# Issuing the load of the next x stripe ahead of the projections of the current one

**Profiler page.** One profiled execution on the slowest core, in us unless ns is written; L12 is line 12 of the kernel. 1 busy time (PEld: TensorE's weight loads), 2 busy tenths in 40 slices (PEclk: granted clock), 3 DMA queues, 4 the chain that ended last, 5 costly groups with the idle time before them and its releaser, 6 DMA issues.

```text
span 4765.2 us, 57440 instructions; the slowest of 8 cores (4736.1 to 4765.2 us)
## 1 busy us (share of the span) xinstructions
PE 3583.1 (75%) x19049; PEld 1211.8 (25%) x19264; DVE 1536.4 (32%) x2006; ACT 2267.7 (48%) x2127; POOL 193.6 (4%) x344
## 2 busy tenths in 40 slices
PE   4346469676888788878887888788878887888765
PEld 2122224121222222222222222222222222222222
DVE  2233234112423252424242424242414231524243
ACT  0000000786555655575557555755565557555600
POOL 0001000000000000000000000000000000000000
PEclk9667679998999998999999999999989999999987
DMA  8754532212332233223322332233223422342143
GB/s 164 152 132 115 130 101 69 86 54 78 91 89 80 85 93 85 81 89 91 85 80 88 92 87 80 86 90 91 80 80 81 101 80 85 88 96 78 55 92 78
DMA packets 746247, 433.76 MB, mean 91 GB/s; under 512 B 679269, under 2 KB 695781, under 8 KB 728553
## 3 DMA queue, kind: packets, MB, share of 16 engines
q1 hardware_dynamic: 706714, 237.12, 20.2%
q0 software_dynamic: 39248, 192.96, 13.9%
HBM read 377.59 MB, written 77.59 MB: 96 GB/s over the span
## 4 chain that ended last, share of the span: by engine, by line
PE 56%; ACT 13%; DVE 13%; DMA 9%; issue 6%; POOL 1%; DVEq 0%; ACTq 0%; SPq 0%; POOLq 0%
ACT es_sb L803 11%; PE ps_o L813 10%; PE ps_s L790 9%; PE ps_d L825 6%; PE ps_w L703 5%; PE ps_w L659 5%; PE ps_g L703 5%; PE ps_g L659 4%; PE psq L312 3%; ACT h_sb L677 2%; PE psq L414 2%; DMA xnat<-x 2%; PE psv L339 2%; DVE r_sb L856 2%; DMA wcast<-w 2%
## 5 line engine op out<-in xcount | busy, mean ns | idle before, releaser
L803 ACT ACTIVATE es_sb<-ps_s 128x1024 bf16<-128x1024 f32 x2048 | 2095.4, 1023 | 1319.5 <-PE ps_s L790 1164.3
L813 PE MATMUL ps_o<-es_sb,v_sb 128*64 128x512 bf16 x4096 | 859.0, 409 | 378.3 <-ACT es_sb L803 317.1
L790 PE MATMUL ps_s<-q_sb,k_sb 64*128 64x512 bf16 x4096 | 818.5, 402 | 109.3 <-DMA q_sb<-q_scr 88.4
L825 PE MATMUL ps_d<-es_sb,ones 128*64 128x512 bf16 x4096 | 839.7, 393 | 0.0
L813 PEld LDWEIGHTS ps_o<-es_sb,v_sb 128*64 128x64 bf16 x4096 | 257.5, 107 | 1027.8 <-issue 1025.0
L790 PEld LDWEIGHTS ps_s<-q_sb,k_sb 64*128 64x128 bf16 x4096 | 192.8, 93 | 976.3 <-issue 976.3
L803 ACT ACT_TABLE_LOAD x15 | 19.2, 1283 | 883.3 <-PE ps_s L790 882.7
L854 DVE COPY dD_sb<-ps_d 128x512 f32<-128x512 f32 x64 | 44.3, 692 | 856.8 <-PE ps_d L825 854.7
L703 PE MATMUL ps_w<-h_sb,w_sb 128*128 128x512 bf16 x993 | 254.1, 406 | 81.8 <-ACT h_sb L677 77.2
L659 PE MATMUL ps_w<-h1b_sb,w_sb 128*128 128x512 bf16 x986 | 256.4, 406 | 66.9 <-DVE h1b_sb L593 54.4
L266 PE MATMUL pst<-id_f,xnat 128*128 128x128 f32 x256 | 67.7, 426 | 287.7 <-DMA xnat<-x 230.9
(11 more groups left out here) (93 smaller groups left out, 2403.3 us busy)
## 6 DMA issues: line engine op xcount, KB each, us to landing
k_sb<-k_scr POOLq DMA_DIRECT2D x64, 1024.0 KB, 5.3
v_sb<-v_scr POOLq DMA_DIRECT2D x64, 1024.0 KB, 7.5
w_sb<-w_scr SPq DMA_DIRECT2D x256, 256.0 KB, 3.3
w_sb<-w_scr SPq DMA_DIRECT2D x128, 512.0 KB, 4.8
xnat<-x SPq DMA_DIRECT2D x8, 2048.0 KB, 12.3
xt_f<-xtf_b SPq DMA_DIRECT2D x64, 256.0 KB, 2.0
w_scr<-wcast SPq DMA_DIRECT2D x64, 256.0 KB, 3.7
wo_sb<-wo_scr SPq DMA_DIRECT2D x64, 256.0 KB, 3.8
```

The costliest lines, as they stand in the source:

```text
L790: fn = lambda e, p=p, b=b, kc=kc, hh=hh: e.matmul(ps_s[kc % 2][:, hh * 512:(hh + 1) * 512], k_sb[b][hh * 64:(hh + 1) * 64, kc * 128:(kc + ...
L803: "act", lambda e, kc=kc, esb=esb: e.activation(es_sb[esb][:], ps_s[kc % 2][:], AF.Exp, scale=SCALE))
L813: tr.op("pe", lambda e, b=b, kc=kc, esb=esb, hh=hh: e.matmul(ps_o[hh * 64:(hh + 1) * 64, :], v_sb[b][:, kc * 128 + hh * 64: kc * 128 + (hh ...
L825: fn = lambda e, kc=kc, esb=esb, hh=hh: e.matmul(ps_d[hh * 64:(hh + 1) * 64, :], ones64[:], es_sb[esb][:, hh * 512:(hh + 1) * 512], start= ...
```

**Old kernel.**

| what | value |
|---|---|
| time, median of two runs | 4761.34 us (4761.13 to 4761.55) |
| the profiled execution: its time, its span | 4766.7 us, 4765.2 us (slowest core, core 4) |
| spans of the eight cores | 4736.1 to 4765.2 us |
| busy share of the span: TensorE, ScalarE, VectorE | 75%, 48%, 32% |
| mean busy share of the DMA engines, first five slices of 119 us | tenths 8, 7, 5, 4, 5 |
| TensorE's idle time before the transposes, ended by the x load | 230.9 us over eight stripes |
| x load, 2 MB, issue to landing | median 12.3 us (10.3 to 19.0) |

**Computes.**

```python
q, k, v = split(x @ Wq + bq), split(x @ Wk + bk), split(x @ Wv + bv)
pattern = einsum('bhid,bhjd->bhij', k, q) / 8
prob    = softmax(pattern, axis=-2)
out     = einsum('bhis,bhid->bhsd', prob, v)
x = layernorm(x + concat(out) @ Wo + bo)
x = layernorm(x + gelu(x @ w1 + b1) @ w2 + b2)
```

**Patch.** The x load leaves `emit_transposes` and becomes a function of its own, which is called ahead of `emit_qv` of the stripe before and of the three jobs behind that. In SyncE's list the load of a stripe now stands before the q store and three jobs instead of behind them. The buffers, the waits and all other orders stay as they were.

```diff
-            def emit_transposes(stp):
+            v_xld_l = [0] * (NST + 1)
+
+            def emit_xload(stp):
                 buf = stp % 2
                 tr.wait("sp", pe, stripe_pe_done[buf])
-                v_xld = 0
                 if "L" in sparts:
-                    v_xld = tr.op("sp", lambda e, stp=stp, b=buf: e.dma_start(
+                    v_xld_l[stp] = tr.op("sp", lambda e, stp=stp, b=buf: e.dma_start(
                         bass.AP(xnat[b], 0, [[4 * E, 128], [E, 4], [1, E]]),
                         bass.AP(x_d.tensor, stp * 512 * E,
                                 [[E, 128], [128 * E, 4], [1, E]])),
                         sem=f"s_x{buf}", n=16)
-                tr.wait("pe", f"s_x{buf}", v_xld)
+
+            def emit_transposes(stp):
+                buf = stp % 2
+                tr.wait("pe", f"s_x{buf}", v_xld_l[stp])
                 for ec in range(NEC if "T" in sparts else 0):
...
             for stp in range(nst_eff + 1):
+                if stp < nst_eff:
+                    emit_xload(stp)
                 if stp >= 1:
                     emit_qv(stp - 1)
                     for _ in range(3):
```

**Effect.** Faster: a run takes 1.7% less time than it did.

With the change the kernel took 4681.24 us (median) against 4772.04 us for the kernel before on the same chip. The ratio on record is not that of these medians: it is 0.9834, interval 0.9797 to 0.9871. On 4761.34 us that is a gain of 79 us, between 61 and 97. The comparison leaves out executions in which the cores of one die ran at a lower granted clock, but one of them, of 4730.19 us, is among the seven that it used. The other six took 4680.0 us in the mean, against 4766.3 us for the kernel before: a ratio of 0.9819 and a gain of 86 us, which is also what the traces show.

What follows compares the result with a forecast made beforehand. It took each first-phase stripe as bound by one serial path: projections, three weight jobs, x load, transposes. Gains of 75 (middle stripes), 13 (last) and 12 us (second) sum to 100 us, giving 4660 us, range 4642 to 4688.

Steps and rivals of the forecast that it cites:

- the load leaves the path, the jobs stay on it: First phase, each stripe: load lands during projections; three jobs remain, third copy waits behind them; about 16 us instead of 31.
- the middle and the last stripes: First phase: gain of 15 us in each of five middle stripes, 75 us together, and about 13 us in the last.
- the held-back store: Store of `xtf_b` behind the three jobs on SyncE's queue: 2.0 us, plus an estimated half microsecond for issue and wakeup.
- I count 12 us: Second stripe's gain: 21 us by the same count, lowered to 12 because its load shares busy DMA engines with large casts.
- The delay of the jobs: Second stripe: the moved load, which took 18.45 us before, shares busy DMA engines with the first large casts and delays them.
- The strongest case against: Every stripe: earlier load slows casts and job writes, held-back stores land late; half of each gain remains, about 4710 us.
- the second phase only shifted: Second phase, after the stripes: it should only shift, with no gain of its own in the 100 us sum.

**Why the prediction was right in its mechanism and too high in its sum.**

**The main cause.** The kernel got faster by 1.7% (ratio 0.9834, interval 0.9797 to 0.9871) because a 2 MB load, which stood between the weight jobs and the transposes of each stripe, now lands while TensorE still projects the stripe before. With that alone, the transposes held back until the casts of the three weight jobs had landed, the kernel stood at 0.9848, and the last stripe's projections began 80.0 us earlier than before, against 86.4 us with the whole change (means of the eight cores).

**Right: the load leaves the path, the jobs stay on it.** The forecast said that the three weight jobs behind the projections would remain in the way and that the third of a stripe's eight copies of transposed groups would wait behind them for one of two buffers. The changed kernel shows just that: the third copy idles 14.70 us and is released by a store that was issued behind the last job write. With eight buffers instead of two that wait is gone, the time from projections to projections falls from 66.8 to 51.8 us up to each of the fourth to seventh stripes, and the kernel stands at 0.9606 of the one before. Up to the third stripe it stays at 66.2 us, since there the load itself comes late behind the four earlier jobs and TensorE waits 13.98 us for it.

**Right with a small error: the middle and the last stripes.** Forecast were 15 us for each of five middle stripes and 13 for the last; the means are 13.9 and 11.7. The forecast gave the held-back store 2.0 us to land and let no other copy wait. In the mean of the middle stripes it took 3.5 us (2.87 in a stripe of the profiled core), and in that stripe the fifth copy waited another 0.72 us for its own buffer.

**Wrong: the second stripe.** This is the step that failed: "I count 12 us" for what it gains, and the mean gain was 5.0. By the count of the other stripes the forecast had 21 us, and it took some 9 off because the load would delay the casts among which it was moved. What it left out was the store. The 5.0 are uncertain by some 5 us, since the stripe began that much earlier in the run that only hid the load; the late store is in both (11.6 and 9.3 us).

- The store behind the jobs was counted at 2.0 us, as in any other stripe. Here it took 11.6 us to land in the mean of the eight cores, 9.6 more than counted (11.88 on the profiled core, where the next store that was waited for took 4.23). The DMA engines were busy for 0.91 of the time from 80 us up to its landing. TensorE's wait of 63.9 us on the load became 30.2 us on the load and 30.8 us on VectorE, which waited for that store.
- The delay of the jobs was foreseen and came: they ended 6.0 us later in the mean (7.4 on the profiled cores). With the store, 21 - 6.0 - 9.6 is about 5, as measured.
- The load was to land during the projections, behind four earlier jobs. In the second stripe these four are the large w1 jobs; they held SyncE's list until 117.5 us, and the projections of the first stripe ended at 113. The load came out behind them and took 25.6 us to land, where it had taken 18.45 us. The trace of before already had this: the same sixteen job writes were issued until 116.5 us. This lateness is not what ended the wait: the load landed at 143 us and the held-back store at 178.5.

The Trainium skill, in "DMA: Bandwidth & Descriptors", section "Issuing engines are not separate DMA queues", says that transfers from different issuing engines run on the same 16 DMA engines and interleave. The trace agrees in the second stripe: moved among GpSimd's casts, the load landed in 25.6 us where it had taken 18.45, and the jobs ended 7.4 us later on the profiled cores.

That the small gain there came from the size of the three jobs alone was tried and fell: with jobs of a quarter of the size in that place the change gained 6.4 us there instead of 5.9 (cores 4 to 7). The DMA engines were as full there, at 1.00, so whether it is they that made the store land late stays open. With eight buffers the second stripe's projections began at 148.7 us instead of 190.1, although the load took about as long to land (24.3 us). So with two buffers it is the held-back store that ended the wait last there, too.

**The sum.** 5.0 + 5 x 13.9 + 11.7 = 86 us by the traces' means, against 100 forecast; 7 of the missing 14 us lie in the second stripe. The forecast time of 4660 us was 21 us too low and the measured 4681.24 lies inside the range of 4642 to 4688. Faster by over 2% had been called the likeliest, at 0.62; the measured gain is 1.7% (1.8% by the traces), and its interval only just reaches 2%. The strongest case against, only half of each stripe's gain and 4710 us, did not come about, though its mechanism, stores that land late, is what cost the second stripe its part. As forecast, the second phase only shifted: the k projections, the next step behind the stripes, began 87.07 us earlier and the profiled span was 87.2 us shorter.

**What to carry to other kernels.**

When a load is moved ahead of a wait, look at what stands behind the same wait in the same list: here the stores that free the buffers of the next step stayed behind the jobs, and freeing these (eight buffers instead of two) brought the ratio from 0.9834 to 0.9606. Price such a move stripe by stripe, and price the stores behind it at the place where they will land. Here the move gained 13.9 us a stripe where the DMA engines had been busy for 0.52 of the time, and 5.0 us in the stripe where they had been busy for 0.94 and the list itself was late, so that it issued the moved load late as well; which of the two weighs more was not told apart.

**What the runs showed that was not expected.**

A 256 KB store of a transposed group took 2.3 us at the median, but 11.88 us in the second stripe of the changed kernel, with the DMA engines busy for 0.91. The second stripe also differs between runs: its projections began at 184.9 us in the run with the load alone, 5 us before those of the whole change, though that edit can only delay the transposes. Its jobs were over 3 us earlier in the mean, and the first store landed in 9.3 us instead of 11.6. The gain of that stripe is therefore known only to some 5 us. Without any move of the load, putting three small jobs in place of three large ones ahead of it brought its projections from 195.5 to 173.2 us (cores 4 to 7), nearly four times what the move brought there.
